# Clearing of the sums divided anew between DMA and GpSimd, and the root add put between the last two adds into the sums

## The edit

Of the first eleven rows of 1024 columns of `agg`, which two transfers on ScalarE's queue cleared from a tile of zeros (six rows, and five behind the hat functions), seven are cleared by one transfer, issued where the first one was, and four by a GpSimd memset each, placed among the gathers of the groups 1 to 4. The columns that ScalarE and VectorE clear stay the same. In the loop, in a step that adds a root product and does not add a mean on VectorE, the root add now stands in front of the fourth add into the sums and no longer behind it; where a mean is added, the order stays.

```diff
--- before.py
+++ after.py
@@ -179,7 +179,8 @@
             pl_f = tmp("pl_f", [GRP, GT, P])
             maps_r = tmp("maps_r", [GRP, GT, MAPS, P])
 
-            ZERO_ROW, ZERO_ROWS = 1024, 11
+
+            ZERO_ROW, ZERO_ROWS = 1024, 7
             zeros = tmp("zeros", [P, ZERO_ROW])
             w_c = tmp("w_c", [P, K, C])
             iota_i = tmp("iota_i", [P, P], I32)
@@ -215,8 +216,10 @@
             rooted = tmp("rooted", [P, 1])
             sweeps_f = tmp("sweeps_f", [1, 1])
             DMA_END = ZERO_ROW * ZERO_ROWS
-            ACT_CUTS = (DMA_END, DMA_END + 2600, DMA_END + 5800, DMA_END + 13200)
-            DVE_CUTS = (DMA_END + 13200, AGG_COLS)
+            POOL_PART, POOL_PARTS = 1024, 4
+            POOL_END = DMA_END + POOL_PART * POOL_PARTS
+            ACT_CUTS = (POOL_END, POOL_END + 2600, POOL_END + 5800, POOL_END + 13200)
+            DVE_CUTS = (POOL_END + 13200, AGG_COLS)
             def turned(table):
                 return table[:].rearrange("g q (e t) -> g q t e", t=GT)
 
@@ -267,10 +270,6 @@
                               ).then_inc(attr_in, 16)
                 act.dma_start(attr_r[full_groups:GRP, 0:tail_edges * D],
                               edge_attr[full_groups * EG:E, :].rearrange("(g e) d -> g (e d)", g=1)).then_inc(attr_in, 16)
-                def clear_rows(n0, n1):
-                    act.dma_start(agg[:, n0 * ZERO_ROW:n1 * ZERO_ROW].rearrange("p (n z) -> p n z", n=n1 - n0),
-                                  zeros[:].unsqueeze(1).broadcast_to([P, n1 - n0, ZERO_ROW])).then_inc(agg_zero_in, 16)
-
                 act.wait_ge(consts_made, 1)
 
                 nc.scalar.activation(rooted[:], zero[:], ACT.Sqrt)
@@ -283,7 +282,8 @@
                 act.wait_ge(dst_in, 3 * 16)
                 act.wait_ge(weights_in, 4 * 16)
                 act.wait_ge(zeros_made, 1)
-                clear_rows(0, 6)
+                act.dma_start(agg[:, 0:DMA_END].rearrange("p (n z) -> p n z", n=ZERO_ROWS),
+                              zeros[:].unsqueeze(1).broadcast_to([P, ZERO_ROWS, ZERO_ROW])).then_inc(agg_zero_in, 16)
                 act.wait_ge(attr_clipped, 1)
                 one_attr = attr_c[:].rearrange("g (q e t d) -> g q t e d", q=GT, t=GT, d=D)
                 for d in range(D):
@@ -293,7 +293,6 @@
                                 maps_r[:, q, 2 * d + n, :].rearrange("g (t e) -> g t e", t=GT), one_attr[:, q, :, :, d],
                                 ACT.Relu, bias=-sign, scale=2 * sign)
                         last.then_inc(hats_made, 1)
-                clear_rows(6, ZERO_ROWS)
                 clear(1)
                 act.wait_ge(weights_done, 2)
                 act.wait_ge(w_bd_zero, 1)
@@ -312,6 +311,9 @@
                 for g in range(EARLY):
                     for t in range(GT):
                         gather(xg_early[:, g, t * C:(t + 1) * C], src_idx[:, g * GT + t:g * GT + t + 1], early_in[g])
+                    if 1 <= g <= POOL_PARTS:
+                        at = DMA_END + (g - 1) * POOL_PART
+                        nc.gpsimd.memset(agg[:, at:at + POOL_PART], 0.0).then_inc(agg_zero, 1)
                 pool.wait_ge(sweeps_made, 1)
                 pool.wait_ge(idx_made, 1)
 
@@ -644,7 +646,7 @@
 
                                 for n in range(len(MAP_PIECES)):
                                     sp.wait_ge(maps_out[n], 16)
-                                sp.wait_ge(agg_zero_in, 2 * 16)
+                                sp.wait_ge(agg_zero_in, 16)
                             sp.dma_start(node_view(c), blocks_view(x, c)).then_inc(x_in[slot], 16)
                             if c == LAST:
                                 sp.dma_start(node_tail(), x[full_blocks * P:N, :]).then_inc(x_in[slot], 16)
@@ -738,8 +740,8 @@
                         def add_window(g, t, start):
                             win = win_of(g)
                             if g == 0 and t == 0:
-                                dve.wait_ge(agg_zero_in, 2 * 16)
-                                dve.wait_ge(agg_zero, 4)
+                                dve.wait_ge(agg_zero_in, 16)
+                                dve.wait_ge(agg_zero, 4 + POOL_PARTS)
 
                             dve.wait_ge(S["win_made"], g * GT + t // 2 * 2 + 2)
                             if g * GT + t:
@@ -855,11 +857,14 @@
                                 scale_mask(s - 1)
                             if old:
                                 add_window(s - 3, 2, starts[2])
-                            if s in close and close[s] not in POOL_CLOSES:
+                            mean_between = s in close and close[s] not in POOL_CLOSES
+                            if mean_between:
                                 add_mean(close[s])
+                            elif s in summing:
+                                add_root(summing[s])
                             if old:
                                 add_window(s - 3, 3, starts[3])
-                            if s in summing:
+                            if mean_between and s in summing:
                                 add_root(summing[s])
 
                         dve.wait_ge(S["win_added"], TILES)
```

## The computation

```python
h = jnp.maximum(_layernorm(x, axis=-1), 0.0)
# basis (E, 9): products of two hat functions of edge_attr
messages = jnp.einsum('ek,ei,kio->eo', basis, h[src], weight)
out = jnp.zeros((N, 32)).at[dst].add(messages)
degree = jnp.zeros((N,)).at[dst].add(1.0)
out = out / jnp.maximum(degree, 1.0)[:, None]
out = out + h @ root_w.T + root_b
return x + out
```

## Baseline

| | |
|---|---|
| median of 3 runs | 596.36 us (595.72 to 596.39) |
| profiled execution | 595.67 us, span 594.2 us |
| TensorE busy | 521.9 us (88%) |
| VectorE busy | 478.4 us (81%) |
| GpSimd busy | 416.1 us (70%) |
| ScalarE busy | 356.5 us (60%) |
| DMA moved | 92.75 MB, mean 156 GB/s |

### Profiler output for the unedited kernel

One profiled execution on the slowest core, in us unless ns is written; L12 is line 12 of the kernel. 1 busy time (PEld: TensorE's weight loads), 2 busy tenths in 40 slices (PEclk: granted clock), 3 DMA queues, 4 the chain that ended last, 5 costly groups with the idle time before them and its releaser, 6 DMA issues. The chain is left out here.

```text
span 594.2 us, 14543 instructions
## 1 busy us (share of the span) xinstructions
PE 521.9 (88%) x4120; PEld 454.5 (76%) x4120; DVE 478.4 (81%) x1342; ACT 356.5 (60%) x1103; POOL 416.1 (70%) x431
## 2 busy tenths in 40 slices
PE   0307999999999999999999999999999999999970
PEld 0206898989998999898888888788788777788760
DVE  6703776778787878888888898898989999988884
ACT  6704767676766677766666656656565556565530
POOL 7777377777777787877777777777777776077122
PEclk9999999999999999999999999999999999999985
DMA  7979767778786999799779798879879788768433
GB/s 168 284 195 185 157 142 149 151 142 178 143 172 124 180 172 168 143 185 158 161 156 172 168 162 154 168 138 176 154 155 169 146 159 167 145 143 165 83 48 55
DMA packets 237294, 92.75 MB, mean 156 GB/s; under 512 B 216600, under 2 KB 222874, under 8 KB 237118
## 3 DMA queue, kind: packets, MB, share of 16 engines
q1 hardware_dynamic: 222332, 79.20, 67.3%
q0 software_dynamic: 12544, 6.45, 7.7%
q10 hardware_dynamic: 2340, 6.18, 3.6%
HBM read 71.60 MB, written 14.41 MB: 145 GB/s over the span
## 5 line engine op out<-in xcount | busy, mean ns | idle before, releaser
L163 POOL DMA_INDIRECT xg<-in_x_dram,src_idx x368 | 348.4, 947 | 118.3 <-issue 106.2
L985 PE MATMUL bank<-w_bd,spread 128*128 128x128 f32 x1764 | 218.5, 278 | 8.9 <-DVE placed L726 8.6
L985 PEld LDWEIGHTS bank<-w_bd,spread 128*128 128x128 f32 x1764 | 205.6, 193 | 16.4 <-DVE placed L726 16.0
L748 DVE TENSOR_TENSOR agg<-agg,bank 128x99 f32 (+4 forms) x392 | 114.2, 291 | 49.4 <-DVE agg L748 14.0
L714 DVE SCALAR_TENSOR_TENSOR spread<-bank,maps 128x1024 f32<-128x1024 f32 x98 | 119.6, 1220 | 36.1 <-DMA maps<-basis_maps 18.2
L997 PE MATMUL bank<-placed,onehot 128*128 128x198 f32 (+4 forms) x784 | 125.1, 300 | 3.5 <-DVE agg L748 2.7
L909 ACT ACTIVATE onehot<-iota_row,minus_plane 128x128 f32<-128x128 f32 x392 | 126.4, 409 | 0.0
L997 PEld LDWEIGHTS bank<-placed,onehot 128*128 128x128 f32 x784 | 107.3, 192 | 7.1 <-DVE agg L748 4.7
L881 ACT ACTIVATE sq<-bank 128x128 f32<-128x128 f32 x98 | 27.2, 278 | 104.9 <-PE bank L967 104.9
L726 DVE TENSOR_TENSOR placed<-scaled,bank 128x384 f32<-128x384 f32 (+4 forms) x98 | 65.2, 665 | 1.0 <-PE bank L985 0.9
L914 ACT ACTIVATE onehot<-onehot 128x512 f32<-128x512 f32 x98 | 61.8, 631 | 0.0
(11 more groups left out here) (118 smaller groups left out, 568.4 us busy)
## 6 DMA issues: line engine op xcount, KB each, us to landing
maps<-basis_maps SPq DMA_DIRECT2D x392, 128.0 KB
node<-in_x_dram SPq DMA_DIRECT2D x48, 256.0 KB, 5.9
out_dram<-node SPq DMA_DIRECT2D x48, 256.0 KB, 3.4
xg<-in_x_dram,src_idx POOLq DMA_INDIRECT x368
agg<-zeros ACTq DMA_DIRECT2D x1, 3072.0 KB, 13.6
agg<-zeros ACTq DMA_DIRECT2D x1, 2560.0 KB, 34.2
basis_maps<-maps_r SPq DMA_DIRECT2D x1, 800.0 KB
basis_maps<-maps_r SPq DMA_DIRECT2D x1, 640.0 KB
```

The lines of the kernel that those rows point to most:

```text
L163: return nc.gpsimd.indirect_dma_start(out=rows, out_offset=None, in_=x, in_offset=bass.IndirectOffsetOnAxis(idx, 0)).then_inc(landed, 16)
L748: nc.vector.tensor_tensor(a, a, ps_win[t][:, 0:win * CW], ALU.add).then_inc(S["win_added"], 1)
L985: last = nc.tensor.matmul(ps_msg[:, 0:GT * C], spread[g % 2][:, n, :], w_bd[:, k, :], start=(n == 0), stop=(n == K - 1))
```

## Expected

The prediction took the start to be bound by transfers, with compute engines waiting for the basis maps behind the clearing. From 596.4 us it took 6.5 and added 1.0 for the moved add: 590.9 us, range 587.5 to 595.0.

## On the chip

Faster: a run takes 0.67% less time than it did.

| | before | after |
|---|---|---|
| median | 595.72 us (5 runs, 594.49 to 596.39) | 591.79 us (5 runs, 590.69 to 592.56) |
| ratio | | 0.9933, 95% interval 0.9916 to 0.9951 |
| span of the profiled execution | 594.2 us | 589.4 us |

A forecast was written before the change was run, and what follows sets the result against it.

The forecast's parts named there:

- 7.3 us less of all DMA engines, 6.5 us of it counted: At the start: four rows, 2.1 MB, leave the clearing's queue ahead of the maps; 6.5 us of 7.3 us gained.
- GpSimd's 4 us don't reach VectorE: GpSimd's gathers: four memsets cost some 4 us, about 2 us missing, but the ring of six groups should shield VectorE.
- The moved add costs 1 us net: Loop steps where VectorE waits for the bias product: last add comes later for TensorE's third window product; 1 us net lost.
- ten steps of 0.2 to 0.4 us: Steps where VectorE waits 2.38 us for the bias product: allowance for the late last add, some ten such steps.
- the gap of 0.21 us: VectorE's gap before the last add into the sums: filled by the moved 0.69 us add; a like gap may reappear behind.
- The strongest way to be slower: Maps no earlier than 45 us, TensorE stalled 0.5 us per root-add step, some 6 us: 602 us; chance of slower 0.06.
- the sum, 6.5 less and 1.0 more: Whole kernel: 596.4 us less 6.5 at the start plus 1.0 for the moved add, 590.9 us.

## Review

### Why the prediction was right in direction and time, and where its terms missed

**The main cause.** The kernel got 3.9 us faster, 595.72 to 591.79 us, because 2.1 MB less of clearing go through the DMA engines ahead of the basis maps, which the first spread on VectorE waits for. That spread came at 36.81 instead of 45.30 us; with the eleven rows back in the DMA, in a single early transfer (the moved root add kept), it came at 45.09 us and the time was 598.07 us beside 595.42; with the four rows cleared by ScalarE instead of GpSimd it came at 36.41 us. With the clearing changed alone the kernel took 589.81 us beside 595.08, 5.4 us less by the ratio. The Trainium skill, "DMA: Bandwidth & Descriptors", section "Queues, rings and completion order", says that each DMA engine takes turns packet by packet between the queues that have work for it; the trace agrees so far as clearing and maps are on two queues that were busy at the same time in the kernel before (31.1% and 47.1% of the 16 engines between 27 and 37 us), and the maps land later the more bytes the clearing has; in the changed kernel the clearing had landed at 26.9 us, 1.1 us behind the issue of the first maps.

**"7.3 us less of all DMA engines, 6.5 us of it counted": right in mechanism, too small at the start, too large at the end.** The share of the clearing's queue fell by 14 points of 50 us, 7.0 us. The first spread gained 8.49 us; why more than 7.0 stays open. The second gained 9.75 us, since the node rows that TensorE waits for came earlier as well (its wait for them fell from 17.9 to 8.9 us). But with the clearing changed alone only 5.4 us reached the end.

**"GpSimd's 4 us don't reach VectorE": held in the changed kernel, with little to spare.** Each memset took 0.97 us, and the gathers came 5.04 us earlier where the loop came almost 10 us earlier. With the four rows on ScalarE they came another 3.2 us earlier and the last spread only 0.5 us. In the changed kernel VectorE waits once for gathered rows, 0.2 us. Where the loop ran faster it did reach VectorE: with the root add put back everywhere it waited 1.7 us in three steps, which grew by 2.2 us, and with it put back only for the chunks with a bias product 2.5 us. With the four rows on ScalarE it never waited.

**"The moved add costs 1 us net": the term that was mis-sized.** Done alone, the move of the root add in front of the fourth add cost 3.4 us (ratio 1.0057, 1.0038 to 1.0077), and 3.0 us in the kernel with one transfer of eleven rows; the loops behind the third spread were 3.0 and 3.1 us longer in these two profiles. The mechanism was the one named: VectorE waits for the bias product, then adds the root product for 0.69 us, and only then makes the fourth add, which TensorE wants for its third window product. TensorE's weight loads of the window products waited 10.1 us for VectorE's adds instead of 4.7, and the 14 steps of that kind in which no chunk is closed grew by 3.6 us, 0.26 us each. I had counted ten steps of 0.2 to 0.4 us, so a step was sized rightly and their number too low, and subtracted the gap of 0.21 us that the move fills; the 13 steps with a bias added on GpSimd did get 2.1 us shorter together, but the steps without either got 1.6 us longer, so that this credit was hardly kept. With the root add put back for the chunks with the bias product only, the weight loads waited 5.0 us instead of 11.2, and the ratio was 0.9912 instead of 0.9933, a difference inside their intervals. On top of the new clearing the whole move cost 1.4 us by the ratios 0.9933 and 0.9910, also inside the intervals. The strongest way to be slower that was named, 0.5 us in every step with a root add and 6 us in all, was added up for 12 steps; there are 49 root adds, of which 32 were moved.

**What the prediction didn't have: VectorE and GpSimd meet anew.** GpSimd's schedule moved by 5 us and VectorE's by 9 to 10, so other operations fell together. In the changed kernel the mask took 2.23 us instead of 0.43, and two single-block means 0.94 and 0.90 instead of 0.24 us, each during a bias add of GpSimd; their steps grew by 1.80, 0.80 and 0.67 us. With GpSimd's bias adds one group later these three were at their usual durations again, one new one came up (0.93 us), and the last spread came 1.3 us earlier; the time was 590.15 us, about 1.1 us less by the ratios, a difference that the intervals don't secure. The Trainium skill, "SBUF — State Buffer", section "SBUF: two separate sides", says that a VectorE operation with two SBUF inputs and a GpSimd operation that reads SBUF exclude each other for a whole instruction, and that the one that starts first goes first. By that rule the mask and the single-block mean, which have two such inputs, are the ones to be hit, and the trace agrees: these two kinds alone are drawn out among VectorE's operations of the changed kernel during a bias add, not the root add, which takes one input from PSUM. The order of starts doesn't agree: the mask's record begins 0.67 us before the bias add's, and the mask was held back all the same; but the profile's times on GpSimd are rough, so this doesn't settle who started first.

**Where the gain went.** The starts of the spreads in the profiled executions show it. At the third spread, before any root add, the changed kernel was 10.2 us ahead of the kernel before; at the last 4.6. Of the 5.6 us between, 3.0 are what the moved root add cost alone. Against the kernel with only the root add moved, in which nothing was drawn out, the other 2.6 us are the three steps with drawn-out operations (3.3 us), the one with the wait for gathered rows (0.4 us), and 1.3 us made up in two steps behind the mask's; 0.3 us are left over. With the clearing changed alone the lead fell from 8.4 to 5.7 us by one drawn-out mean (its step 1.36 us longer) and the three waits for gathered rows (2.2 us), less 0.9 us regained. So this kernel lost about as much to coincidences and waits, 2.7 us, as the changed one, and entered the loop 1.8 us less far ahead; that is why, in these two profiles, the old order gave it only 1.0 us at the last spread and not the 3 us that the moved add cost alone. Whether its smaller lead at the third spread comes back in every execution wasn't measured.

So the sum, 6.5 less and 1.0 more, came out near the truth, 590.9 against 591.79 us, with both terms off, and that is luck: 10 us less at the start, then 3 us lost to the order and in the profiled execution 2.6 us to coincidences and a wait that the prediction didn't have.

### What to carry to other kernels

Work that is moved by DMA only to fill memory stands in line with the transfers that the first real work waits for: read which transfer ends the first idle time, and count the bytes of every queue ahead of it. An operation that waits for another engine should not be put in front of one that a third waits for only to fill a gap: the gaps of 0.21 us were cheap, the stalls behind them were not. A shift of one engine against another by a few microseconds changes which operations collide, so a difference of one or two microseconds should be looked through for single long durations before the edit is given the credit or the blame.

### What the runs showed of the hardware that was not expected

A VectorE operation drawn out by GpSimd ends right behind GpSimd's operation, even where its record begins first: the mean of 212.94 us, 0.24 us as a rule, ended at 214.54, and the bias add of 213.20 us at 214.48; that of 279.54 us ended at 280.48, and the bias add of 279.14 us at 280.42. At its usual duration the mean of 212.94 us would have ended 0.02 us before the bias add's record began. A mean of 301.48 us in the changed kernel, which met only the last 0.10 us of a bias add, took its usual 0.24 us. The loss can thus be as long as the GpSimd operation, 1.28 us, and a little more: the mask, recorded from 116.86 us on and ended at 119.09, 0.29 us behind the bias add, lost 1.80 us. TensorE can make part of it up: of the mask's 1.80 us some 0.86 were regained four steps later.
